# Pausing GpSimd with two memsets, loading weights and residuals in place, three sample buffers

**Profile.** The page is one execution under the profiler, slowest core; times in us unless marked ns, Lnnn a source line. Parts: engine busy times, 40 slices in busy tenths (PEclk is TensorE's granted clock), DMA queues, the critical chain, the costliest instruction groups (busy, mean ns, idle before and its releaser), DMA issues.

```text
span 642.1 us, 8597 instructions
## 1 busy us (share of the span) xinstructions
PE 577.0 (90%) x2568; PEld 423.2 (66%) x2568; DVE 434.4 (68%) x1288; ACT 321.1 (50%) x702; POOL 400.3 (62%) x598
## 2 busy tenths in 40 slices
...
GB/s 302 246 361 224 355 211 152 289 164 181 131 181 96 189 163 146 212 308 200 164 150 182 160 131 272 285 233 145 116 137 147 145 187 126 32 2 1 0 1 131
DMA packets 47984, 110.07 MB, mean 171 GB/s; under 512 B 7607, under 2 KB 15863, under 8 KB 47810
## 3 DMA queue, kind: packets, MB, share of 16 engines
...
## 4 chain that ended last, share of the span: by engine, by line
PE 63%; POOL 10%; DMA 10%; DVE 10%; ACT 3%; issue 3%; SPq 1%; ACTq 0%; DVEq 0%; POOLq 0%
PE bank L596 13%; PE bank L598 13%; PE bank L597 13%; POOL patch L572 7%; PE bank L705 7%; DVE samp L1130 4%; PE bank L779 4%; DMA res<-in_x 3%; DMA patch<-patch_table,idx_all 3%; POOL tick L577 3%; PE bank L694 3%; PE bank L713 2%; PE bank L630 2%; DMA patch<-patch_tables,idx_all 2%; PE bank L658 1%
## 5 line engine op out<-in xcount | busy, mean ns | idle before, releaser
L572 POOL DMA_INDIRECT patch<-patch_tables,idx_all x216 | 233.1, 1079 | 76.4 <-DVE samp L1130 46.9
L1130 DVE SCALAR_TENSOR_TENSOR samp<-patch,wgt_all,samp 128x128 f32<-128x128 f32 x864 | 236.0, 345 | 61.1 <-ACT samp L860 60.7
L860 ACT ACTIVATE samp<-patch,wgt_all 128x128 f32<-128x128 f32 x288 | 97.9, 394 | 84.6 <-PE bank L694 46.2
L572 POOL DMA_INDIRECT patch<-patch_table,idx_all x72 | 77.1, 1071 | 40.3 <-DVE idx_all L1037 22.9
L577 POOL TENSOR_TENSOR tick<-tick 1x1 f32<-1x1 f32 x288 | 84.2, 292 | 5.3
L705 PE MATMUL bank<-sampT,w 128*128 128x512 f32 x144 | 77.0, 635 | 6.9 <-ACT sampT L868 6.9
L694 PE MATMUL bank<-ident_r,samp 128*128 128x128 f32 x288 | 45.0, 284 | 24.2 <-DVE samp L1130 24.1
L694 PEld LDWEIGHTS bank<-ident_r,samp 128*128 128x128 f32 x288 | 35.9, 146 | 46.1 <-DVE samp L1130 35.0
L596 PE MATMUL bank<-x_high,l1w_high 128*128 128x512 f32 x128 | 54.8, 428 | 0.1
L868 ACT ACTIVATE sampT<-bank 128x512 f32<-128x512 f32 x72 | 42.0, 589 | 23.1 <-PE bank L694 15.0
L598 PE MATMUL bank<-x_high,l1w_low 128*128 128x512 f32 x128 | 50.7, 396 | 0.0
...
## 6 DMA issues: line engine op xcount, KB each, us to landing
...
patch<-patch_table,idx_all POOLq DMA_INDIRECT x72, 5.3
...
```

Of the source, the lines that this page charges most:

```text
L572: pool.indirect_dma_start(patch[:, n % SLOTS].rearrange("p a c -> p (a c)"), None, patches_n if i else patches_0, bass.IndirectOffsetOnAxi ...
L860: act.activation(samp[:, u % 2, t, :], patch[:, g % SLOTS, 0, :], ACT.Copy, scale=wgt_all[:, i, (HT * h + t) * TAPS + k, 0:1]).then_inc(we ...
L1130: dve.scalar_tensor_tensor(o_, g_, w_, o_, ALU.mult, ALU.add).then_inc(blended, 1)
```

**Starting point.**

- measured times: 649.37, 634.75, 649.59 us, median 649.37
- profiled execution: 643.9 us, its span 642.1 us
- busy: TensorE, VectorE, GpSimd, ScalarE: 577.0, 434.4, 400.3, 321.1 us
- TensorE busy from 300 to 400 us, and from 540 to 642 us: 99.73 of 100 us, 98.18 of 102 us
- first gather; last wait for a gather of image 0 on the chain: 27.53 us; 146.62 us
- GpSimd's waits for VectorE's blends, from 27 to 215 us: 15.2 us in 8 waits
- chain that ended last: TensorE, GpSimd, DMA, VectorE: 63%, 10%, 10%, 10%

**Reference program.**

```python
# x: (4, 512, 32, 32); four layers in a row, fp32
out = relu(bn1(conv1_w @ x))                            # 512 -> 128 channels
offset = conv3x3(out, off_w) + off_b                    # 18 offsets per pixel
out = relu(bn2(deform_conv3x3(out, offset, conv2_w)))   # 9 taps, each a bilinear sample of 4 pixels
x = relu(bn3(conv3_w @ out) + x)                        # residual
corr = l2norm(local_self_correlation(x, 5))             # 25 shifts
x = relu(W @ concat(x, corr) + b)
x = relu(bn(w3 @ relu(bn(conv3x3(relu(bn(w1 @ x)))))) + x)     # bottleneck, twice (L2, L3)
```

**Change tried.** Behind each gather GpSimd does two memsets of 120 elements, each waiting for the one before, in place of the addition. The later weights are loaded at the start, straight into the space of their own low parts, so the high part is rounded from there and the low part is made in place. Residuals are loaded into the space of `x1`'s low part, each of the eight pieces of an image in its own place, once the image before has been read by `gram` and `mixA`. `xa` holds one image instead of two. `samp` and `sampT` have three buffers. `borders` and the splits of `l1w` wait for less. The order of the items is a new one throughout; it is cut to its first and some later lines.

```diff
-RES = 2
 RING = 4
+SAMPS = 3
+PAUSE = 120
 ORDER = """
-conv1.0.0 conv1.0.1 mid.0.0 taps.0.0 mid.0.1 tapped.0.0 taps.0.1 taps.0.2 tapped.0.1 midT.0.1 tapped.0.2 pixels.0.1
-shift.0 table.0.1 midT.0.0 positions.0 conv1.1.0 pixels.0.0 table.0.0 mid.1.0 gather.0.0.0 taps.1.0 xload.2.0
...
+conv1.0.0 conv1.0.1 mid.0.0 split.4 split.2 split.5 scale.0 splitlow.4 taps.0.0 mid.0.1 taps.0.1 tapped.0.0 taps.0.2
+tapped.0.1 midT.0.1 tapped.0.2 split.6 shift.0 res.0.0.2 res.0.0.3 pixels.0.1 table.0.1 scale.1 positions.0 midT.0.0
+w3turn pixels.0.0 table.0.0 split.3 res.0.1.1 xload.1.0 splitlow.2 gather.0.0.0 splitlow.3 xload.1.1 splitlow.6
...
-        wr = {n: two(f"l{n}w1", [P, KC, P]) for n in (2, 3)}
...
+        with ExitStack() as whole_values:
+            whole = {n: sb(f"{n}_whole", v, stack=whole_values) for n, v in shapes.items()}
+        low = {n: sb(f"{n}_low", v, fp32r) for n, v in shapes.items()}
+        pair = {n: [sb(f"{n}_high", v, fp32r), low[n]] for n, v in shapes.items()}
...
-        samp = sb("samp", [P, 2, HT, P])
-        sampT = sb("sampT", [P, 2, HALF])
-        res = sb("res", [P, RES, HALF])
+        samp = sb("samp", [P, SAMPS, HT, P])
+        sampT = sb("sampT", [P, SAMPS, HALF])
...
+        def residual(h, m):
+
+            return whole["x1"][:, m, PADK + HR * h:PADK + HR * (h + 1), :]
...
-            load_x(1, 0)
-            load_x(1, 1)
+            for n in (2, 3, 4, 5, 6, 0, 1):
+                d = SPLITS[n][1]
+                sp.dma_start(raw_of(n), d if len(d.shape) == 2 else d.rearrange("p a b -> p (a b)"))\
+                  .then_inc(ld_raw[n], 16)
...
-                    sp.wait_ge(conv1_done, nth(("conv1", i - 2, 0), ("conv1", i - 2, 1)))
+                    sp.wait_ge(conv1_done, nth(("conv1", i - 1, h)))
                     load_x(i, h)
-                elif it[0] == "stage":
...
-                    if n >= RES:
-                        b = n - RES
-                        sp.wait_ge(x1_low, nth(("xlow", b // (2 * KC), b // KC % 2, b % KC)))
-                    sp.dma_start(res[:, n % RES, :], x_v[i, :, m, h * HALF:(h + 1) * HALF])\
-                      .then_inc(ld_res[n % RES], 16)
+                    if i:
+                        sp.wait_ge(gram_done, nth(*(("gram", i - 1, g) for g in range(h, h + 3))))
+                        sp.wait_ge(mixA_done, nth(*over("mixA", i - 1, h)))
+                    sp.dma_start(residual(h, m), grid_rows(x_v[i, :, m, h * HALF:(h + 1) * HALF]))\
+                      .then_inc(ld_res[h][m], 16)
...
-                        pool.wait_ge(ticked, ticks[0] + 1)
-                        pool.tensor_tensor(tick[:, 1:2], tick[:, 0:1], tick[:, 0:1], ALU.add).then_inc(ticked, 1)
-                        ticks[0] += 1
+                        for _ in range(2):
+                            if pauses[0]:
+                                pool.wait_ge(paused, pauses[0])
+                            pool.memset(pause[:], 0.0).then_inc(paused, 1)
+                            pauses[0] += 1
...
-                    if n >= 2:
-                        act.wait_ge(turned, nth(("turn", (n - 2) // UNITS, (n - 2) % UNITS)))
+                    if n >= SAMPS:
+                        act.wait_ge(turned, nth(("turn", (n - SAMPS) // UNITS, (n - SAMPS) % UNITS)))
```

More of the change, by code:

```diff
@@ L49 @@
[L49 to L78, removed]
@@ new lines @@
+w3turn pixels.0.0 table.0.0 split.3 res.0.1.1 xload.1.0 splitlow.2 gather.0.0.0 splitlow.3 xload.1.1 splitlow.6
+gather.0.0.1 conv1.1.0 gather.0.1.0 res.0.1.3 turnw.0 xload.2.0 turnw.1 split.0 gather.0.1.1 conv1.1.1 splitlow.0
+splitlow.5 weigh.0.0.1 weigh.0.1.0 blend.0.0.1 gather.0.2.0 xload.2.1 weigh.0.1.1 mid.1.1 split.1 weigh.0.0.0
+splitlow.1 blend.0.0.0 blend.0.1.1 gather.0.2.1 mid.1.0 midT.1.1 taps.1.0 blend.0.1.0 taps.1.2 pixels.1.1 res.0.0.1
+turn.0.0 taps.1.1 gather.0.3.0 conv1.2.1 w3scale weigh.0.2.1 weigh.0.2.0 blend.0.2.0 blend.0.2.1 gather.0.3.1
@@ new lines @@
+weigh.0.3.0 midT.1.0 xload.3.1 turn.0.1 corrw tapped.1.2 gather.0.4.0 sampT.0.0 turn.0.2 tap.0.0 conv1.2.0
+gather.0.4.1 mid.2.1 weigh.0.4.0 sampT.0.1 tapped.1.0 blend.0.4.0 gather.0.5.0 tapped.1.1 midT.2.1 weigh.0.3.1 shift.1
+blend.0.3.0 mid.2.0 pixels.2.1 blend.0.3.1 pixels.1.0 gather.0.5.1 table.1.0 taps.2.1 positions.1 xload.3.0 taps.2.0
+gather.0.6.0 taps.2.2 turn.0.3 weigh.0.4.1 sampT.0.3 conv1.3.1 tapped.2.2 table.1.1 tapped.2.0 gather.0.6.1
+weigh.0.5.1 blend.0.4.1 w3back weigh.0.5.0 sampT.0.2 gather.0.7.0 blend.0.5.0 turn.0.4 midT.2.0 blend.0.5.1
@@ new lines @@
+gather.0.7.1 turn.0.5 conv1.3.0 tap.0.1 weigh.0.7.0 weigh.0.6.0 weigh.0.6.1 tapped.2.1 sampT.0.4 gather.0.8.0
+blend.0.7.0 blend.0.6.1 tap.0.2 blend.0.6.0 sampT.0.5 mid.3.1 gather.0.8.1 midT.3.1 mid.3.0 weigh.0.7.1 blend.0.7.1
+pixels.3.1 shift.2 midT.3.0 pixels.2.0 tap.0.3 table.3.1 weigh.0.8.0 gather.0.9.0 table.2.1 blend.0.8.0 weigh.0.8.1
+pixels.3.0 blend.0.8.1 table.3.0 table.2.0 gather.0.9.1 tap.0.4 res.0.0.0 positions.2 turn.0.7 res.0.1.0 res.0.1.2
+taps.3.1 turn.0.6 tapped.3.1 sampT.0.6 turn.0.8 gather.0.10.0 tap.0.5 tap.0.6 weigh.0.9.1 sampT.0.7 gather.0.10.1
@@ new lines @@
+tap.0.7 taps.3.0 weigh.0.9.0 weigh.0.10.0 gather.0.11.0 blend.0.9.0 weigh.0.10.1 sampT.0.8 blend.0.10.1 tap.0.8
+gather.0.11.1 blend.0.9.1 blend.0.10.0 gather.0.12.0 tapped.3.0 weigh.0.11.1 hid.0.0 blend.0.11.1 weigh.0.11.0
+gather.0.12.1 w3s blend.0.11.0 out0.0.0.0 turn.0.9 gather.0.13.0 sampT.0.9 out0.0.0.3 turn.0.10 weigh.0.12.0 taps.3.2
+weigh.0.12.1 out0.0.0.1 out0.0.0.2 xsum.0.0.3 xsum.0.0.2 gather.0.13.1 tap.0.9 xhigh.0.0.2 turn.0.11 xsum.0.0.0
+xsum.0.0.1 blend.0.12.0 xhigh.0.0.1 gather.0.14.0 xhigh.0.0.3 xlow.0.0.3 weigh.0.13.1 tapped.3.2 blend.0.13.1
@@ new lines @@
+xhigh.0.0.0 shift.3 gather.0.14.1 weigh.0.13.0 sampT.0.10 blend.0.12.1 sampT.0.11 weigh.0.14.0 blend.0.13.0
+gather.0.15.0 corrlow turn.0.13 blend.0.14.0 tap.0.10 tap.0.11 turn.0.12 gather.0.15.1 positions.3 sampT.0.12
+weigh.0.14.1 tap.0.12 weigh.0.15.0 gather.0.16.0 weigh.0.16.0 weigh.0.15.1 blend.0.14.1 gather.0.16.1 xlow.0.0.2
+turn.0.14 xlow.0.0.0 xlow.0.0.1 blend.0.15.0 gram.0.0 gather.0.17.0 blend.0.15.1 weigh.0.16.1 sampT.0.13 blend.0.16.1
+tap.0.13 gather.0.17.1 sampT.0.14 turn.0.15 blend.0.16.0 mixA.0.0.1 weigh.0.17.0 sampT.0.15 blend.0.17.0 gather.1.0.0
@@ new lines @@
+tap.0.14 tap.0.15 weigh.0.17.1 blend.0.17.1 turn.0.16 gather.1.0.1 sampT.0.16 turn.0.17 tap.0.16 sampT.0.17
+weigh.1.0.0 tap.0.17 blend.1.0.0 gather.1.1.0 hid.0.1 out0.0.1.3 weigh.1.0.1 out0.0.1.2 blend.1.0.1 out0.0.1.1
+gather.1.1.1 xsum.0.1.3 turn.1.0 xsum.0.1.2 out0.0.1.0 xsum.0.1.1 xhigh.0.1.2 mixA.0.0.0 gather.1.2.0 xhigh.0.1.1
+xlow.0.1.2 sampT.1.0 xlow.0.1.1 xhigh.0.1.3 xsum.0.1.0 xlow.0.1.3 xhigh.0.1.0 tap.1.0 weigh.1.1.0 xlow.0.1.0 borders
+weigh.1.1.1 blend.1.1.0 gram.0.1 weigh.1.2.0 blend.1.1.1 gather.1.2.1 copies.0.0 gram.0.2 blend.1.2.0 copies.0.1
@@ new lines @@
+gather.1.3.0 win.0.0.0 win.0.0.1 turn.1.1 copies.0.2 gram.0.3 win.0.0.2 sampT.1.1 gather.1.3.1 weigh.1.2.1 win.0.0.3
+tap.1.1 mixA.0.0.3 root.0.0 copies.0.3 norm.0.0 gather.1.4.0 win.0.1.0 corrT.0.0 blend.1.2.1 mixA.0.0.2 gsT.0.0
+gather.1.4.1 win.0.1.1 gslow.0.0 weigh.1.4.0 turn.1.2 res.1.0.1 win.0.1.2 weigh.1.3.1 mixB.0.0.1 mixB.0.0.0 mixB.0.0.3
+sampT.1.2 gather.1.5.0 mixA.0.1.3 win.0.1.3 mixhigh.0.0.1 mixhigh.0.0.0 mixlow.0.0.1 root.0.1 norm.0.1 mixB.0.0.2
+weigh.1.3.0 gather.1.5.1 mixA.0.1.0 mixhigh.0.0.3 mixhigh.0.0.2 mixlow.0.0.3 mixlow.0.0.0 blend.1.3.0 corrT.0.1
@@ new lines @@
+mixA.0.1.2 gsT.0.1 weigh.1.4.1 mixlow.0.0.2 gather.1.6.0 weigh.1.5.1 blend.1.3.1 weigh.1.5.0 mixA.0.1.1 gslow.0.1
+blend.1.4.0 gather.1.6.1 blend.1.4.1 mixB.0.1.2 res.1.1.2 res.1.1.0 mixB.0.1.0 turn.1.3 mixhigh.0.1.0 res.1.0.3
+mixB.0.1.3 tap.1.2 res.1.0.0 mixhigh.0.1.3 blend.1.5.0 res.1.0.2 gather.1.7.0 mixhigh.0.1.2 mixB.0.1.1 red.0.2.0
+sampT.1.3 res.1.1.3 mixhigh.0.1.1 mixlow.0.1.0 res.1.1.1 weigh.1.6.0 mixlow.0.1.3 weigh.1.6.1 mixlow.0.1.2
+gather.1.7.1 turn.1.4 mixlow.0.1.1 redval.0.2.0 tap.1.3 blend.1.5.1 redhigh.0.2.0 red.0.2.1 redlow.0.2.0 blend.1.6.0
@@ new lines @@
+gather.1.8.0 turn.1.5 blend.1.6.1 cvA.0.2.0 sampT.1.5 redval.0.2.1 sampT.1.4 gather.1.8.1 redhigh.0.2.1 weigh.1.7.0
+redlow.0.2.1 weigh.1.8.0 weigh.1.7.1 blend.1.8.0 blend.1.7.1 turn.1.6 tap.1.4 gather.1.9.0 blend.1.7.0 cvA.0.2.1
+sampT.1.6 weigh.1.8.1 gather.1.9.1 blend.1.8.1 cvB.0.2.0 gather.1.10.0 cvB.0.2.1 weigh.1.9.1 cvval.0.2.0 blend.1.9.1
+gather.1.10.1 cvhigh.0.2.0 tap.1.5 cvval.0.2.1 cvlow.0.2.0 turn.1.7 cvhigh.0.2.1 turn.1.8 weigh.1.9.0 tap.1.6
+sampT.1.7 blend.1.9.0 cvlow.0.2.1 ex.0.2.0.3 gather.1.11.0 sampT.1.8 ex.0.2.0.1 exval.0.0.3 weigh.1.10.1 ex.0.2.0.0
@@ new lines @@
+blend.1.10.1 gather.1.11.1 exval.0.0.1 turn.1.9 ex.0.2.0.2 exhigh.0.0.1 weigh.1.10.0 exlow.0.0.1 tap.1.7 blend.1.10.0
+exval.0.0.0 tap.1.8 gather.1.12.0 exhigh.0.0.0 ex.0.2.1.1 exval.0.0.2 weigh.1.11.0 blend.1.11.0 hid.1.0 ex.0.2.1.2
+exhigh.0.0.3 exlow.0.0.0 exhigh.0.0.2 ex.0.2.1.0 sampT.1.9 gather.1.12.1 exlow.0.0.2 exval.0.1.1 ex.0.2.1.3
```

(107 more changed lines are left out.)

270 lines of the change are left out of this document (73 added, 197 removed).

**Outcome.** The kernel now needs 7.0% more time.

The changed kernel took 682.44 us (median of 10, 678.39 to 687.45), the kernel before 646.67 us on the same chips (median of 10): a ratio of 1.070, interval 1.0635 to 1.0767. Each of the ten of the changed kernel is slower than the slowest of the kernel before, 655.94 us. It is slower, above the range of the prediction. The profiled execution took 680.29 us instead of 643.9 us, its span 678.5 us instead of 642.1 us.

What follows compares the result with a forecast made beforehand. TensorE was taken as nearly always busy behind 200 us, gathers as setting the pace in image 0. Gains of 6, 6 and 5 us less 3 us made 14 us off 643.9 us: 630 us, between 606 and 650 us.

Steps and rivals of the forecast that it cites:

- the pause was charged for image 0 alone: Image 0's 72 gathers: two memsets make each cost some 1.5 us, 108 us instead of 94 us, a loss of 14 us.
- The step that failed in image 0: Sampling of image 0: unstretched memsets, a third sample buffer and early weight splits give back 20 us of 25 us.
- a gain of 6 us: Image 0's sampling, net: 20 us given back against 14 us lost to the longer pause.
- The residuals: VectorE's 10.9 us wait behind residual loads: loaded in place they come early, gaining 6 us for images 0 and 3.
- The start: Kernel start: weights loaded ahead of the second image delay the first gather by an estimated 3 us.
- The fuller TensorE: TensorE: being fuller, at a better clock, gives an estimated 5 us.
- The way to the other side: Strongest opposing case: stretched memsets, pace 1.6 us or more, ScalarE held up at start; 655 us; chance of slower 0.10.

**Why the prediction was wrong.**

**The main cause.** The two memsets lengthen the step from gather to gather from 1.31 to 1.55 us, and that makes GpSimd the limit of all four images: of the 531.1 us between its first and its last gather it now waits for VectorE for only 22.2 us. Put alone into the kernel before the memsets gave 678.2 us against 642.02 us, 1.056 times; the changed kernel, 682.44 us, with the addition in their place took 634.74 us. Nothing else in the change costs time in sum at the old pace: with the addition it is 1.4% faster than the kernel before.

**The step that cost most: the pause was charged for image 0 alone.** Its price was right: I took a gather with two memsets for some 1.5 us, and it measured 1.55 us. But I charged it for the 72 gathers of image 0, 14 us, and put the other 216 at nothing, on the ground that behind 200 us TensorE is nearly always busy. That busy share held at the old pace. From the last gather of image 0 to the last of all it was 380.8 us before and 404.1 us now, 23.3 us longer. That is the largest part of the 36.4 us that the profiled execution lost; the others are 5.8 us by which the first gather is later and 7.9 us in image 0, and behind the last gather 0.6 us were won.

Between the first and the last of the 288 gathers 499.9 us passed before and 531.1 us now. GpSimd's waits for VectorE's blends ahead of a gather (us, times), before and now, and its gathers and additions before:

```profile
  DVE samp L1130: 54.7, 28
```

```profile
  DVE samp L1116: 22.2, 60
```

```profile
L572 POOL DMA_INDIRECT patch<-patch_tables,idx_all x216 | 233.1, 1079 | 76.4 <-DVE samp L1130 46.9 <-issue 4.0
L577 POOL TENSOR_TENSOR tick<-tick 1x1 f32<-1x1 f32 x288 | 84.2, 292 | 5.3
L572 POOL DMA_INDIRECT patch<-patch_table,idx_all x72 | 77.1, 1071 | 40.3 <-DVE idx_all L1037 22.9 <-DVE samp L1130 7.9 <-issue 0.8
```

The terms: 288 x 0.23 us, about 66 us, for the pace; 6 us more stretching, that is, time by which single instructions run over their usual length (63 us before, in gathers and additions, 69 us now, in gathers); 32.5 us less waiting for the blends (54.7 to 22.2 us); 5.4 us less for a wait ahead of two memsets of another buffer, `hp`. That is 34 us, beside 31.2 us measured. All these waits came to 60.1 us before, less than the price of 66 us, and 22.2 us of them stayed. With the memsets alone, old order and two buffers, the waits for the blends were 27.2 us: it is the slower pace, more than the third buffer, that took them away.

**The step that failed in image 0: that memsets would not be stretched, and that this, the third buffer and the early splits of the weights would give back 20 us.** The memsets were not stretched, 0.225 us at most where an addition had taken 4.51 us. But the gathers were, over the whole kernel by 69 us instead of 32 us. In image 0, added up over the trace, additions and gathers were stretched by 18.8 us before, the gathers alone by 16.3 us now; the waits for the blends fell from 7.9 to 3.2 us. So some 7 us came back, not 20 us. From the first to the last gather of image 0 it was 119.1 us before and 127.0 us now: a loss of 7.9 us where I had a gain of 6 us. No run took the third buffer or the early splits by themselves.

What holds the gathers up is not shown; the trace of the changed kernel has only a coincidence. A gather of 4.22 us lies over most of a run of 18 blends on VectorE, and ends 1.4 us behind it.

```profile
359.51 4.82 DVE L1116 SCALAR_TENSOR_TENSOR samp<-patch,wgt_all,samp 128x128 f32<-128x128 f32 x18
```

```profile
361.53 4.22 POOL L566 DMA_INDIRECT patch<-patch_tables,idx_all  x1 [0.16 <-DVE samp L1116]
```

The Trainium skill's page "SBUF — State Buffer", section "Who interferes with whom", says that a VectorE instruction with two SBUF inputs contends with a GpSimd instruction that reads SBUF, not with one that only writes it. The trace agrees for the small instructions: the blends read `patch` and `samp`; an addition, which reads, took up to 7.08 us, and of the changed kernel's 576 memsets, which only write, none took over 0.225 us, although 220 lie wholly under blends. For the gathers, up to 5.31 us with the addition put back, it is open which of their steps is held up. In the changed kernel blends cover 61% of the time of the 48 gathers that are stretched by over 0.3 us and 28% of that of the 193 that are stretched by 0.05 us at most; yet 24 of the latter lie wholly under blends. No run took the blends away, so that they are the cause is not shown.

**The residuals.** VectorE's 10.9 us behind residual loads are gone, as I said. The 6 us that I booked for it, for images 0 and 3, show nowhere: image 0 lost time, and behind the last gather it is 114.0 us instead of 114.6 us.

**The start.** I estimated 3 us, worked out from no row, for the weights that are loaded ahead; the first gather starts at 33.36 us instead of 27.53 us, 5.8 us later, behind the store of its table. With the addition put back it starts at 33.31 us and the kernel still takes only 0.9856 times as long as the one before (0.9781 to 0.9932). Where the memsets set the pace, the late start is not made up: the changed kernel's first gather is 5.1 us later than with the memsets alone in the kernel before, and from there to the last it wins back 2.1 us.

**The fuller TensorE.** The 5 us that I estimated for a fuller TensorE at a better clock, from no row either, went the other way: its idle time (span less busy time) rose from 65.1 to 93.4 us, and its mean granted clock fell from 0.960 to 0.947.

**The way to the other side** that I named was stretched memsets, a pace of 1.6 us or more, and weight loads that hold up ScalarE at the start, with 655 us. No memset was stretched; the pace, 1.55 us, came near it by the memsets' own length; and the chain at the start does pass through the load of a late weight and its rounding on ScalarE (`l3w`, 7.32 to 17.17 us). The time was still 27 us too low: nothing in the prediction charges images 1 to 3.

**What stays open.** With one memset behind each gather the changed kernel took 642.34 us and without any 642.19 us, 7.6 us above the one with the addition, at the same pace or a faster one. The gathers are stretched more there, by 83 us against 58 us in gathers and additions together; whether that costs the 7.6 us, and why the addition lessens it, was not tried.
